# Second attention layer of a small vision tower: written-out last passes, keys spread by ScalarE, gathers reordered

**Trace summary.** How to read it: one execution, slowest core, us unless ns; L and a number is a source line. 1 busy time by engine, 2 the same in 40 slices (tenths; PEclk the granted TensorE clock), 3 DMA queues, 4 the chain that set the end, 5 groups by cost and what they waited for, 6 DMA issues and landing times.

```text
span 528.5 us, 10042 instructions
## 1 busy us (share of the span) xinstructions
PE 413.6 (78%) x3336; PEld 363.9 (69%) x3336; DVE 361.5 (68%) x854; ACT 252.2 (48%) x488; POOL 242.9 (46%) x243
## 2 busy tenths in 40 slices
PE   5889989896767999999991642658776567999993
PEld 4678878674357999999990422536665453899992
DVE  4667777864669999999995453666885534665543
ACT  1155555544426888888871111433555542422230
POOL 0102666656653545454567778887111320134420
PEclk9999999988778999999996655787888878799998
DMA  8997111111164999999965367466554522053201
GB/s 280 406 403 273 59 57 56 62 55 63 61 210 166 308 323 313 308 320 316 313 212 191 106 104 130 110 121 100 76 75 66 75 26 71 0 160 95 111 0 61
DMA packets 102268, 82.48 MB, mean 156 GB/s; under 512 B 69434, under 2 KB 74970, under 8 KB 102106
## 3 DMA queue, kind: packets, MB, share of 16 engines
q1 hardware_dynamic: 96090, 69.18, 44.7%
q0 software_dynamic: 6144, 12.87, 8.2%
HBM read 55.99 MB, written 29.94 MB: 163 GB/s over the span
## 4 chain that ended last, share of the span: by engine, by line
PE 43%; DVE 27%; issue 11%; DMA 7%; POOL 5%; ACT 4%; SPq 2%; DVEq 1%; POOLq 0%; ACTq 0%
PE psum L1505 30%; PE psum L1857 4%; POOL spare L1419 4%; DVE y_rows L873 3%; DVE N_low L878 3%; PE psum L1766 2%; DVE work L865 2%; DVE hid_high L885 2%; DMA ctx_flat<-CX 2%; DVE dn_low L891 1%; PE psum L1553 1%; PE psum L1612 1%; DVE hid_low L884 1%; DMA qkv_flat<-work 1%; POOL room L1419 1%
## 5 line engine op out<-in xcount | busy, mean ns | idle before, releaser
L1505 PE MATMUL psum<-N_high,w_high 128*128 128x256 f32 (+1 forms) x264 | 83.4, 316 | 3.4 <-DVE N_low L878 3.3
L1393 POOL DMA_INDIRECT expert_rows<-row,slots x64 | 63.0, 984 | 47.1 <-issue 26.7
L1400 POOL TENSOR_TENSOR w_low<-gu_w,w_high 128x768 fp32r<-128x768 f32 x30 | 55.5, 1850 | 61.7 <-ACT w_high L1216 61.7
L1505 PE MATMUL psum<-N_low,w_high 128*128 128x256 f32 (+1 forms) x264 | 80.5, 305 | 0.0
L1505 PE MATMUL psum<-N_high,w_low 128*128 128x256 f32 (+1 forms) x264 | 80.1, 303 | 0.0
L1419 POOL DMA_INDIRECT spare<-expert_results,used_slots x48 | 50.0, 1041 | 15.2 <-issue 13.3
L1505 PEld LDWEIGHTS psum<-N_high,w_high 128*128 128x128 f32 x264 | 51.7, 196 | 4.3 <-issue 4.3
L1505 PEld LDWEIGHTS psum<-N_low,w_high 128*128 128x128 f32 x264 | 51.6, 196 | 0.0
L1505 PEld LDWEIGHTS psum<-N_high,w_low 128*128 128x128 f32 x264 | 51.6, 195 | 0.0
L1174 ACT ACT_TABLE_LOAD x36 | 46.2, 1283 | 9.5 <-DMA tok_b<-in_tok_b 8.8
L1725 PE MATMUL psum<-const,N 128*128 128x128 f32 x16 | 4.5, 372 | 44.0 <-DVE N L961 44.0
(11 more groups left out here) (223 smaller groups left out, 1102.7 us busy)
## 6 DMA issues: line engine op xcount, KB each, us to landing
gu_w<-in_gu_w SPq DMA_DIRECT2D x32, 384.0 KB, 4.2
expert_rows<-zeros SPq DMA_DIRECT2D x2, 4096.0 KB, 23.2
dn_w<-in_dn_w SPq DMA_DIRECT2D x32, 256.0 KB, 3.4
xrows<-expert_rows SPq DMA_DIRECT2D x32, 256.0 KB, 3.9
expert_results<-y_rows SPq DMA_DIRECT2D x32, 256.0 KB, 3.6
gu_w<-in_w SPq DMA_DIRECT2D x9, 384.0 KB, 3.6
qkv_flat<-work SPq DMA_DIRECT2D x8, 384.0 KB, 3.0
room<-comb_flat SPq DMA_DIRECT2D x3, 784.0 KB, 4.6
```

The costliest lines, as they stand in the source:

```text
L1393: pool.indirect_dma_start(table, bass.IndirectOffsetOnAxis(ap=slots[:, t, k:k + 1], axis=0), row[t % 2][:], None, bounds_check=E0 * ROWS - ...
L1400: nc.gpsimd.tensor_tensor(gu_low[u][:], gu_w[u][:].rearrange("p k n -> p (k n)"), gu_high[u][:].bitcast(F32), ALU.subtract).then_inc(gu_lo ...
L1505: mm = nc.tensor.matmul(dst, a, b, start=(n == 0), stop=(n == len(terms) - 1))
```

**Starting point.**

| | us |
|---|---|
| median of 3 runs | 532.71 (530.52 to 534.66) |
| the profiled execution's own time | 530.3 |
| its span | 528.5 |
| TensorE busy | 413.6 (78%) |
| VectorE busy | 361.5 (68%) |
| ScalarE busy | 252.2 (48%) |
| GpSimd busy | 242.9 (46%) |

**Task.**

```python
# 16 images, 49 tokens each, 256 features, 16 heads of 16
h = patches(x) @ W + b
h = h + L0_attn(layernorm(h))            # causal, rotary
h = h + L0_ffn(layernorm(h))             # 32 experts, top 8, capacity 256
a = layernorm(h)                         # from here: the second layer
Q, K, V = (a @ w + bias for w, bias in qkv)
# the reference reshapes without a transpose: a head is a run of rows
Q, K, V = (m.reshape(B * 16, 49, 16) for m in (Q, K, V))
ctx = softmax(Q @ K.T / 4) @ V
out = ctx.reshape(B, 49, 256) @ wo + bo + a
h = h + layernorm(out) * gamma + beta
n = layernorm(h)
scores = sigmoid(n @ router.T)           # 8 experts, best group, top 2
y = sum(comb[e] * ((silu(n @ wg[e]) * (n @ wu[e])) @ wd[e]) for e in range(8))
h = h + y + (silu(n @ sg) * (n @ su)) @ sd
```

**Change tried.** Four things change in the second attention. GpSimd gathers the highest ranks of tiles 0 and 1 first, with the last two weight splits of the first experts between them, and in its passes makes the residual rows of tile t ahead of the gather of tile t+3, where it gathered tiles 3 and 4 first. VectorE's masked key product becomes two masked copies on ScalarE, behind the copy of the queries. SyncE stores the projections of tile t ahead of the reload of context t-2 (but for one pass), and TensorE projects keys and values of tile 1 ahead of the turning of tile 0. The passes from tile 7 on are written out on each engine in an order of their own; there the projection of the results moves to another bank of PSUM (for tiles 4 to 7), and the first half of the second layer's first expert stands ahead of the last tiles' routing, on rows of the tiles 0 to 3 alone. The number of filler matmuls changes from 38 to 25.

```diff
+        def projected_rows(t):
+
+            return psum[:, 4 if t < TILES - 4 else 3, D:2 * D]
...
-            for t in range(TILES + 2):
+            for t in range(TILES - 1):
                 if among(t - 1):
                     load_queries_and_keys(t - 1)
-                    if among(t + 1):
-                        load_values(t - 1)
+                    load_values(t - 1)
                 if among(t - 2):
                     move_results(t - 2)
-                if among(t - 1) and not among(t + 1):
-                    load_values(t - 1)
+                if t < TILES - 2:
+                    store_qkv(t)
                 if among(t - 2):
                     load_results(t - 2)
-                if among(t):
+                if t == TILES - 2:
                     store_qkv(t)
+            load_queries_and_keys(TILES - 2)
+            load_values(TILES - 2)
+            store_qkv(TILES - 1)
+            move_results(TILES - 3)
+            load_queries_and_keys(TILES - 1)
+            load_results(TILES - 3)
+            move_results(TILES - 2)
+            load_values(TILES - 1)
+            load_results(TILES - 2)
+            move_results(TILES - 1)
+            load_results(TILES - 1)
...
-            def key_pairs(t):
-                ve.wait_ge(qk_turned, t + 1)
-                keys = psum[:, 3, 0:KD * P].rearrange("p (m q) -> p m q", q=SLOT)[:, :, 0:S]
-                keys = keys.unsqueeze(2).to_broadcast([P, 4, 2, S])
-                mask = repeat(spread(cols("pair_mask"), 4), S)
-                nc.vector.tensor_tensor(KB1[t % 2], keys, mask, ALU.mult).then_inc(kb1_ready, 1)
...
+            def scaled_moments(t):
+                steps.wait()
+                moments_of(stats_z, moments_z, var_z)
+                scale_residual(t)
+
+            def stream_moments(t):
+                finish_stream(t)
+                steps.wait()
+                row_stats(H[:, t, :], stats_h)
+                steps.wait()
+                moments_of(stats_h, moments_h, var_h)
...
-                if among(t - 1):
-                    key_pairs(t - 1)
...
+            def residual_stats(t):
+                add_residual(t)
+                ve.wait_ge(z_ready, t + 1)
+                row_stats(Z[t % 2][:], stats_z)
+                scaled_moments(t)
+
+            new_rows(TILES - 1)
+            final_rows(TILES - 5)
+            residual_stats(TILES - 4)
+            add_qkv_bias(TILES - 1)
+            scale_heads(TILES - 3)
+            stream_moments(TILES - 4)
+            largest_scores1(TILES - 2)
+            shift_scores(TILES - 2)
+            final_rows(TILES - 4)
+            scale_heads(TILES - 2)
+            largest_scores1(TILES - 1)
+            shift_scores(TILES - 1)
+            residual_stats(TILES - 3)
+            stream_moments(TILES - 3)
+            scale_heads(TILES - 1)
+            final_rows(TILES - 3)
+            for t in range(TILES - 2, TILES):
+                residual_stats(t)
+                stream_moments(t)
+                final_rows(t)
...
+            def key_pairs(t):
+                keys = psum[:, 3, 0:KD * P].rearrange("p (m q) -> p m q", q=SLOT)[:, :, 0:S]
+                for o in range(2):
+                    ins = nc.scalar.activation(KB1[t % 2][:, :, o, :], keys, ACT.Copy, scale=cols("pair_mask")[:, o:o + 1])
+                ins.then_inc(kb1_ready, 1)
...
+            exponentials1(TILES - 3)
+            copy_results(TILES - 4)
+            copy_rows(TILES - 1)
+            copy_probs1(TILES - 3)
+            load_table(ACT.Sqrt)
+            root_z_of(TILES - 4)
+            copy_queries(TILES - 2)
+            key_pairs(TILES - 2)
+            root_h_of(TILES - 4)
+            load_table(ACT.Exp)
+            exponentials1(TILES - 2)
+            copy_probs1(TILES - 2)
+            final_copies(TILES - 5)
+            copy_queries(TILES - 1)
+            key_pairs(TILES - 1)
+            copy_results(TILES - 3)
+            exponentials1(TILES - 1)
+            load_table(ACT.Sqrt)
+            copy_probs1(TILES - 1)
+            root_z_of(TILES - 3)
+            copy_results(TILES - 2)
+            root_h_of(TILES - 3)
+            final_copies(TILES - 4)
+            root_z_of(TILES - 2)
+            final_copies(TILES - 3)
+            root_h_of(TILES - 2)
+            copy_results(TILES - 1)
+            final_copies(TILES - 2)
+            root_z_of(TILES - 1)
+            root_h_of(TILES - 1)
+            final_copies(TILES - 1)
...
-            with pool.Fori(0, E0 // 2 - 1) as i:
+            with pool.Fori(0, E0 // 2 - 2) as i:
                 for u in range(2):
                     low_weights(i * 2 + (u + 2), u)
 
@@ -1470,29 +1560,28 @@
                 split_part(n, u, KD * 2 * I1, NW, 2, down1_split)
 
             pool.wait_ge(weights_ready, 1)
-            for k in (7, 6, 5, 4, 3):
-                gather_early(0, k)
-            for k in (2, 1, 0):
-                gather_early(1, k + 5)
-                gather_early(0, k)
-            for k in reversed(range(5)):
-                gather_early(1, k)
+            for u in range(2):
+                gather_early(u, TOP0 - 1)
+                low_weights(E0 - 2 + u, u)
+            for t, k in ((0, 6), (0, 5), (0, 4), (1, 6), (0, 3), (1, 5), (1, 4), (0, 2), (0, 1), (0, 0),
+                         (1, 3), (1, 2), (1, 1), (1, 0)):
+                gather_early(t, k)
             for k in reversed(range(TOP0)):
                 gather_early(2, k)
             pool.wait_ge(late_loaded, 16 * len(late))
-            for t in range(-1, TILES + 4):
-                if among(t + 4) and t + 4 > 2:
-                    gather(t + 4)
+            for t in range(TILES + 4):
                 if among(t):
                     residual_rows(t)
+                if among(t + 3):
+                    gather(t + 3)
...
-                if among(t - TILES) and t < TILES + 2:
-                    split_weights(t - TILES, 0, t - TILES, False)
+                if TILES - 1 <= t <= TILES:
+                    split_weights(t - TILES + 1, 0, t - TILES + 1, False)
...
+                if t >= TILES - 2:
+                    pe.wait_ge(z_ready, TILES - 3)
...
-                if t >= 2:
+                if 2 <= t < TILES - 2:
                     pe.wait_ge(z_ready, t - 1)
                 if t >= 3:
-                    pe.wait_ge(logits_copied, t - 2)
+                    pe.wait_ge(logits_copied, t - 2 if t < TILES - 2 else t - 3)
...
-                if t == TILES + 1:
-                    pe.wait_ge(cx1_ready, TILES)
-                    keep_running(14, 0)
-                    pe.wait_ge(cx1_stored, 32 * TILES)
-                    keep_running(5, 0)
-                if t == TILES + 2:
-                    pe.wait_ge(z_ready, TILES)
-                    keep_running(10, 0)
...
+                if t == 1:
+                    project_keys_and_values(t)
+                if among(t - 1):
+                    turn_queries_and_keys(t - 1)
+                if t != 1:
+                    project_keys_and_values(t)
+                if among(t - 1):
+                    score_pairs(t - 1)
+
+            turn_results(TILES - 4)
+            turn_rows1(TILES - 1)
+            turn_probs1(TILES - 3)
+            project_results(TILES - 4)
+            project_queries(TILES - 1)
+            project_keys_and_values(TILES - 1)
+            attend(TILES - 3)
+            turn_queries_and_keys(TILES - 2)
+            score_pairs(TILES - 2)
+            pe.wait_ge(qkv_ready, TILES)
+            keep_running(6, 0)
+            turn_probs1(TILES - 2)
+            turn_final_rows(TILES - 5)
+            attend(TILES - 2)
+            route(TILES - 5)
+            turn_queries_and_keys(TILES - 1)
+            score_pairs(TILES - 1)
+            turn_results(TILES - 3)
+            project_results(TILES - 3)
+            keep_running(3, 0)
+            turn_probs1(TILES - 1)
+            attend(TILES - 1)
+            turn_results(TILES - 2)
+            turn_final_rows(TILES - 4)
+            project_results(TILES - 2)
+            route(TILES - 4)
+            pe.wait_ge(pool_setup, 1)
             pe.wait_ge(down1_split, 1)
+            pe.wait_ge(n3_split, HT)
+            gate_up(0, 0)
+            turn_final_rows(TILES - 3)
+            route(TILES - 3)
+            turn_results(TILES - 1)
+            turn_final_rows(TILES - 2)
+            project_results(TILES - 1)
+            route(TILES - 2)
+            pe.wait_ge(z_ready, TILES)
+            keep_running(12, 5)
+            turn_final_rows(TILES - 1)
+            route(TILES - 1)
+            keep_running(4, 5)
```

More of the change, by code:

```diff
@@ L1004, in add_residual @@
                 ve.wait_ge(residual_ready, t + 1)
-                nc.vector.tensor_tensor(Z[t % 2][:], psum[:, 4, D:2 * D], residual[t % 3][:], ALU.add).then_inc(z_ready, 1)
+                nc.vector.tensor_tensor(Z[t % 2][:], projected_rows(t), residual[t % 3][:], ALU.add).then_inc(z_ready, 1)
             def scale_residual(t):
```

(48 more changed lines are left out.)

**After the run.** The kernel now needs 3.8% less time.

The changed kernel takes 512.41 us (median of 4 runs, 510.66 to 517.04) where the kernel before, timed beside it, takes 533.68 us. The ratio is 0.9617, with a 95% interval of 0.9532 to 0.9702: about 20 us faster. The profiled execution itself took 510.66 us, and its span is 508.9 us against 528.5.

The account below looks back on a forecast made before the run. The prediction took waits, not any engine's work, to set the time while the second attention fills and drains. Filling 11, steady passes 1.5 and draining 6.5 sum to 19 us, from 532.7 to about 513.5 us, range 505 to 522.

Parts of the forecast that it names:

- The main term: Filling of the second attention: VectorE's wait ahead of tile 2 goes once GpSimd makes tile 0's residual before both gathers, 8.9 us.
- A smaller step beside it: Filling, GpSimd's queue: the next gather ends at about 313 us and stays ahead of the passes.
- Early gathers and projecting first: Filling: combining of tile 1 starts up to 2.6 us sooner, and scores of tile 0 come about 2 us sooner again.
- the transfers in the passes: Filling: some 2.5 us given back, since one more pass reloads its queries while gathers load the DMA queues.
- The keys on ScalarE: Steady passes: the key product leaves VectorE, 0.5 us in each of some three passes that VectorE bounds, 1.5 us.
- The tail: Draining, last attend to second expert stage: 5 us from tile 7's earlier store and attend, 1.5 more from the first expert.
- the early half of the first expert: Draining: the first expert's first half no longer stands behind the last router product, 1.5 us.

**Why the prediction was right, and where its steps missed.**

The forecast was 513.5 us with 505 to 522; 512.41 was measured. The main term was right. That the total came out so close is in part luck: a gain that had been given no price made up for several that were put too high.

**The main cause was named and sized about rightly.** In the kernel before, VectorE stood idle for 8.88 us before it could normalize tile 2, because the residual of tile 0 stood behind the gathers of tiles 3 and 4 on GpSimd's queue. The forecast took 8.9 us for it. Making the residual first, and nothing else, takes the kernel before to 524.28 us, 8.0 us faster (4.2 to 11.8 by the interval). Putting only that back into the changed kernel gives 521.81 us, worse by 9.4 us by the two medians and by 11.6 by the two ratios to the kernel before (which took 530 to 534 us in the different rounds, so the two ways differ), and the trace then shows an 11.5 us wait at the same place. The order of one engine's queue is the largest single cause of the 20 us. A smaller step beside it missed: the next gather was to end near 313 us and to stay ahead of the passes; it ended at 315.25 us, and VectorE waited 2.35 us for its rows.

**Early gathers and projecting first: 4.6 us were forecast, at most 3.5 came.** The forecast took 2.6 us for two gathers moved under the last experts, and 2 us for keys and values of tile 1 projected ahead. Rows of tile 1 were complete 1.5 us sooner (VectorE begins on them at 293.77 instead of 295.24), and no more, since GpSimd then waited 0.99 and 1.72 us ahead of two gathers for the last experts' results to be stored. Scores of tile 0 came 3.45 us sooner (312.45 against 315.90), 2.0 more than that, as forecast. No run took these two parts alone, and little of the 3.5 us is seen further on. With the residual first and the store late, it took 100.7 us from tile 0 to tile 7 without these parts and 99.9 with them, the keys on ScalarE and the written-out tail.

**The step that failed is the transfers in the passes.** The forecast took back 2.5 us because one more pass would reload queries beside gathers, and gave no price to the store of the projections, which now goes ahead of the reload of the context on SyncE. Some is given back: the pass from tile 5 to tile 6 takes 14.47 us instead of 13.77. But the passes from tile 2 to tile 7 were 2.5 us shorter in all. With only the store put back behind the reload, the kernel took 517.24 us, worse by 4.8 us (medians) or 6.4 (ratios), and SyncE stood 11.8 us behind the context's transfers instead of 2.1. The trace before had the sign of it: in the pass of tile 2 the projections were ready at 336.41 us (335.45 + 0.96) and their store was issued at 338.94, behind the reload at 338.27.

```profile
335.45 0.96 DVE L969 TENSOR_TENSOR work<-psum,bqkv 128x768 f32<-128x768 f32 x1 [1.05 <-PE psum L1505]
338.27 0.62 SPq L594 DMA_DIRECT2D y_rows<-ctx_flat  x2
338.94 0.39 SPq L557 DMA_DIRECT2D qkv_flat<-work  x1
```

This is the second cause of the gain. All eight traces agree with it: from tile 1 to tile 7 it takes 4.1 to 6.6 us less with the store ahead, though traces of one and the same arrangement differ by up to 4.0 us.

**The keys on ScalarE: 1.5 us were forecast, none is shown.** The price was read from the product's 0.55 us on VectorE. It lay in a gap: the sum of the statistics waits for the statistics anyway. Without the product that step is 0.24 us shorter, and the multiplication behind it 0.23 us longer (0.90 against 0.67), as it now starts at 380.21 us, 0.11 us into a product of GpSimd's residual work, where with the key product it started 0.34 us into the same one. It ends 1.01 us behind the start of GpSimd's product in both traces, so what is won ahead of it is lost in it. With GpSimd idle, at 411.33 us in the same trace, it takes 0.48.

```profile
380.10 0.73 POOL L1532 TENSOR_TENSOR H<-H,beta 128x256 f32<-128x256 f32 x1
```

```profile
411.33 0.48 DVE L1029 SCALAR_TENSOR_TENSOR Z<-Z,moments_z,gamma 128x256 f32<-128x256 f32 x1
```

The last looped pass takes 13.62 us with the keys on either engine. With them back on VectorE the kernel took 515.04 us, 2.6 us more by the medians with overlapping intervals; what is longer there is the tail, by 3.0 us, about half of it (1.5 us) in one run of twenty products where TensorE's clock was lower. Whether the keys have a part in the rest is open. The Trainium skill, page "GPSIMD Engine Reference", section "Specifications", says that GpSimd's interfaces to SBUF are shared with VectorE, with contention for VectorE instructions that read two inputs from SBUF; this multiplication is one, and the trace agrees, with 0.48 us alone and 0.90 beside GpSimd.

**The tail: 6.5 us were forecast, some 3 to 5 came.** In the two traces it is 5.0 us shorter. The attend of tile 7 ends sooner, and its scaling starts 30.4 us behind the start of tile 7 instead of 33.6 (415.41 - 385.00, and 433.47 - 399.89): 3.2 us, where 5 were forecast. Projections of tile 7 were stored 4.1 us sooner relative to it (392.98 - 385.00 against 411.95 - 399.89), but the chain of waits then ran through TensorE and ScalarE at work on tile 6, and not through the transfer of tile 7. From that scaling to the first expert's addition it is 1.8 us shorter, where the forecast had 1.5 for the early half of the first expert. No run took the early half alone, and this stretch varies by as much between executions of the same program. The written-out tail with the keys on ScalarE, and none of the filling, makes 527.88 us of 530.05, ratio 0.9943 (0.9905 to 0.9982), so 3.0 us; the rest of the change without the tail makes 514.46 us, above the whole by 2.05 us (medians) or 5.2 (ratios). Its size is known only as 2 to 5 us.

**The sum.** Undone one at a time, the residual's place is worth 9.4 us and the store's place 4.8 by the medians; the tail alone gives 3.0, and the two traces show up to 3.5 for the early gathers with the projections first. That is 20.7 us, against 21.3 by the medians for the whole and 20.4 by its ratio. By the ratios the first two are 11.6 and 6.4 us, and the sum is 24.5. So the parts account for the gain, but the close sum is no proof of each size.

**What to carry to other kernels.**

When an engine that only helps (here GpSimd) has gathers and small products in one queue, ask of each small one who waits for it: work for two tiles ahead must not stand before work that releases a buffer now. The same holds for the engine that issues transfers, where a store whose data are ready must not stand behind a reload that waits for a round trip. And before an instruction is moved off a busy engine, look at what surrounds it: one that fills the wait between two dependent instructions costs less than its length (here 0.24 us for a product of 0.55).

**What was not expected of the hardware.**

TensorE's clock in the tail is not fixed by the program. In windows that begin within 0.3 us of the start of tile 7, in the five traces with the written-out tail, the granted clock first falls to 0.50 to 0.57, close to the lower level of 1.2 GHz, in the 12 us after a stretch in which TensorE was busy 10.1 to 10.7 of 14 us. The next 12 us are at 0.79 in the changed kernel, 0.80 with the store put back, 0.89 with the tail alone, 0.91 with the residual put back and 0.64 with the keys on VectorE (whose program differs). The windows of the changed kernel, with the columns busy time of each engine, granted clock (0.88, then 0.50), share of the DMA engines, GB/s:

```profile
385.00:399.00 14.00, 10.53 (x108) 8.33 (x108) 8.22 (x20) 8.02 (x15) 1.41 (x2) 0.88 0.66 86
399.00:411.00 12.00, 9.71 (x90) 7.22 (x89) 3.48 (x6) 5.38 (x11) 3.59 (x6) 0.50 0.41 47
```

From the addition of the last residual to the first expert's addition it took 17.87 us in the changed kernel and 19.83 with the residual put back, whose program is the same from there on; in the windows around the end of that stretch (432 to 443 us, and 438 to 450) the clock was 0.79 and 0.72. The lower clock is the likely cause, but no run held all else equal. So a gain of 1 to 2 us in such a stretch can't be read from one trace.

Passes that reload queries beside gathers vary as well: with the same instructions on SyncE the third and fourth pass took 15.75 and 14.55 us in the changed kernel and 13.81 and 13.38 without the written-out tail. What made those transfers land sooner was not tried.
